# Filters of the first two chunks of each group, issued from other queues than the input spectra

### What is the reference?

```python
def _stu_conv(phi, u, n):
    Vf = jnp.fft.rfft(phi, n=n, axis=0)
    Uf_p = jnp.fft.rfft(u, n=n, axis=1)
    ...
    U_plus = jnp.fft.irfft(Vf[None, :, :, None] * Uf_p[:, :, None, :], n=n, axis=1)[:, :sl]
...
    out = jnp.einsum('btkd,k,kde->bte', U_plus, s, Mpp)
    out = out + jnp.einsum('btkd,k,kde->bte', U_minus, s, Mpm)
...
for i, frac in enumerate((1, 2, 4, 8)):
    xi = x[:, :T // frac]
    si = _stu(xi, sigma, phi, M_u[i], M_phi_plus[i], M_phi_minus[i])
```

### What does the change do?

The filter transfers of the chunks 0 and 1 of every group leave SyncE's program. For group 0, ScalarE issues those of the even pieces and GpSimd those of the odd pieces, with `M` loaded by GpSimd between its two sets. For groups 1 to 3, GpSimd issues all 72 early in the block, after it has zeroed `F`. SyncE issues 6 transfers for such a chunk where it issued 18, and at the start of the block it issues the input spectra ahead of `inv`. TensorE waits on new semaphores for the filters of these chunks. All later chunks are loaded as before.

```diff
+            def load_filters(eng, g, i, s, pars, done):
+                half = g.pieces // 2
+                run = g.segs * VK * 2
+                Fs = F[:, g.n, s].rearrange("p (w z) -> p w z", z=run)
+                for copy, f_part in enumerate((0, 1, 0)):
+                    for ri in range(2):
+                        row = (2 * copy + ri) * g.pieces
+                        at = ...
+                        for par in pars:
+                            eng.dma_start(Fs[row + par:row + g.pieces:2], bass.AP(filt.tensor, at + par * (PLANE + VK * 2), [[VK * 2, half], [F_BIN, g.bins], [1, run]])).then_inc(done, 16)
...
                 @block.sync
...
-                        if first and g.n:
-                            sp.wait_ge(f_zero, g.n)
...
+                        if not first:
+                            load_filters(sp, g, i, s, range(2), u_in[s])
+                        for copy, u_part in enumerate((0, 0, 1)):
                             for ri in range(2):
...
                                 sp.dma_start(U[row:row + g.pieces], ...).then_inc(u_in[s], 16)
-                                for par in range(2):
-                                    ...
-                                    sp.dma_start(Fs[row + par:row + g.pieces:2], ...).then_inc(u_in[s], 16)
...
+                    load(groups[0], 0, 0, True)
+                    load(groups[0], 1, 1, True)
                     sp.dma_start(inv[:].rearrange("p d r -> p (d r)"), dft[:, DFT_N:]).then_inc(inv_in, 16)
                     sp.wait_ge(inv_in, 16)
-                    load(groups[0], 0, 0, True)
-                    load(groups[0], 1, 1, True)
...
                 @block.gpsimd
...
+                    load_filters(pool, groups[0], 0, 0, (1,), f_odd[0])
                     load_matrices(groups[0])
+                    load_filters(pool, groups[0], 1, 1, (1,), f_odd[1])
...
+                    for n in range(1, len(GROUPS)):
+                        pool.wait_ge(f_zero, n)
+                        for s in range(2):
+                            load_filters(pool, groups[n], s, s, range(2), f_others)
...
                 @block.tensor
...
-                            pe.wait_ge(u_in[s], g.loads + (j + 1) * g.per_load)
+                            if isinstance(j, int) and j == 0:
+                                if g.n:
+                                    pe.wait_ge(f_others, 16 * 12 * 2 * (len(GROUPS) - 1))
+                                else:
+                                    pe.wait_ge(f_even[s], 16 * 6)
+                                    pe.wait_ge(f_odd[s], 16 * 6)
+                                pe.wait_ge(u_in[s], g.loads + g.first_load)
+                            else:
+                                pe.wait_ge(u_in[s], g.loads + g.first_load + j * g.per_load)
...
                 @block.scalar
                 def _(act):
+                    load_filters(act, groups[0], 0, 0, (0,), f_even[0])
+                    load_filters(act, groups[0], 1, 1, (0,), f_even[1])
```

More of the change, by code:

```diff
@@ L1372, in program @@
             u_in = [sem("u_in0"), sem("u_in1")]
+            f_even = [sem("f_even0"), sem("f_even1")]
+            f_odd = [sem("f_odd0"), sem("f_odd1")]
+            f_others = sem("f_others")
             c_mm = sem("c_mm")
@@ L1402, in __init__ @@
                     self.per_load = 16 * 18
+                    self.first_load = 16 * 6
                 def z(self):
@@ L1414, in program @@
                 item += g.items
-                loads += g.chunks // 2 * g.per_load
+                loads += g.first_load + (g.chunks // 2 - 1) * g.per_load
             CHUNKS, ITEMS = chunk, item
+            def load_filters(eng, g, i, s, pars, done):
[5 more added lines that the diff above has]
+                        row = (2 * copy + ri) * g.pieces
+                        at = i * (g.bins * F_BIN) + (f_part * F_HL + ri * F_RI + (g.seg0 - half + 8) * (VK * 2))
+                        for par in pars:
+                            eng.dma_start(Fs[row + par:row + g.pieces:2], bass.AP(filt.tensor, at + par * (PLANE + VK * 2), [[VK * 2, half], [F_BIN, g.bins], [1, run]])).then_inc(done, 16)
             with nc.Block() as block:
@@ L1421, in load @@
                     def load(g, i, s, first=False):
-                        if first and g.n == 2:
+                        if first and g.n == 2 and i == 0:
                             sp.wait_ge(c_mm, UNITS * g.chunk)
@@ L1428, in load @@
                             sp.wait_ge(u_zero, 2)
-                        if first and g.n:
-                            sp.wait_ge(f_zero, g.n)
                         half = g.pieces // 2
                         U = area16[:, s * g.slot:s * g.slot + g.bins * PIECE].rearrange("p (w z) -> p w z", z=PIECE)
-                        run = g.segs * VK * 2
-                        Fs = F[:, g.n, s].rearrange("p (w z) -> p w z", z=run)
-                        for copy, (u_part, f_part) in enumerate(((0, 0), (0, 1), (1, 0))):
+                        if not first:
+                            load_filters(sp, g, i, s, range(2), u_in[s])
+                        for copy, u_part in enumerate((0, 0, 1)):
                             for ri in range(2):
@@ L1439, in load @@
                                 sp.dma_start(U[row:row + g.pieces], bass.AP(ufreq.tensor, at, [[PIECE, g.pieces], [U_BIN, g.bins], [1, PIECE]])).then_inc(u_in[s], 16)
-                                for par in range(2):
-                                    at = i * (g.bins * F_BIN) + (f_part * F_HL + ri * F_RI + par * (PLANE + VK * 2) + (g.seg0 - half + 8) * (VK * 2))
-                                    sp.dma_start(Fs[row + par:row + g.pieces:2], bass.AP(filt.tensor, at, [[VK * 2, half], [F_BIN, g.bins], [1, run]])).then_inc(u_in[s], 16)
                     def load_x(t, g):
@@ L1461, in _ @@
                         if g.n != 1 and g.n < 3:
-                            load(groups[g.n + 1], 1, 1)
+                            load(groups[g.n + 1], 1, 1, True)
                         for t in range(g.item // 2, (g.item + g.items) // 2):
@@ L1466, in _ @@
                             sp.wait_ge(u_zero, 4)
-                            load(groups[2], 1, 1)
+                            load(groups[2], 1, 1, True)
                 @block.gpsimd
```

### What does the profiler show before the change?

How to read it: one execution, slowest core, us unless ns; L and a number is a source line. 1 busy time by engine, 2 the same in 40 slices (tenths; PEclk the granted TensorE clock), 3 DMA queues, 4 the chain that set the end, 5 groups by cost and what they waited for, 6 DMA issues and landing times.

```text
span 3089.0 us, 74414 instructions
## 1 busy us (share of the span) xinstructions
PE 2751.8 (89%) x30969; PEld 2199.6 (71%) x30969; DVE 1186.3 (38%) x1908; ACT 948.8 (31%) x1354; POOL 344.3 (11%) x346
## 2 busy tenths in 40 slices
PE   2398899689958977999999999989999987999998
PEld 1277777556644436888888888878888875777887
DVE  4655455867883342222222222222222212222221
ACT  1033333667761342222222222222222211222221
POOL 1543344023300001000000000020000000000000
PEclk9599999999999998999999999999999998999999
DMA  5111111000001453222222222353333332222111
GB/s 186 34 40 40 45 44 38 2 3 3 3 1 67 170 222 92 65 61 63 63 61 65 60 63 61 64 140 55 52 52 53 52 90 47 41 38 72 24 22 33
DMA packets 139942, 184.43 MB, mean 60 GB/s; under 512 B 37813, under 2 KB 83223, under 8 KB 138519
## 3 DMA queue, kind: packets, MB, share of 16 engines
q1 hardware_dynamic: 134871, 164.53, 20.7%
q0 software_dynamic: 4864, 16.78, 1.7%
HBM read 125.60 MB, written 55.64 MB: 59 GB/s over the span
## 4 chain that ended last, share of the span: by engine, by line
PE 53%; SPq 5%; DMA 3%; issue 1%; DVE 0%; ACT 0%; POOL 0%; DVEq 0%; POOLq 0%
PE psZ L1543 40%; PE psC L1523 10%; SPq L1442 4%; PE psZ L1565 3%; DMA F<-filt 2%; SPq L1439 1%; DMA xo<-spill 1%; PE psT L1556 1%; DVE Y L1656 0%; DMA inv<-dft 0%; ACT Y L1612 0%; POOL area L1498 0%; DVE xo L1673 0%; POOL out_x L1494 0%; ACT zT L1629 0%
## 5 line engine op out<-in xcount | busy, mean ns | idle before, releaser
L1543 PE MATMUL psZ<-Y,M 128*128 128x256 f32 x6144 | 1496.6, 387 | 0.0
L1543 PEld LDWEIGHTS psZ<-Y,M 128*128 128x128 f32 x6144 | 1113.0, 191 | 143.5
L1656 DVE COPY Y<-psC 128x1024 f32<-128x1024 f32 x384 | 470.0, 1224 | 1265.7 <-PE psC L1523 1265.7
L1612 ACT ACTIVATE Y<-psC 128x1024 f32<-128x1024 f32 x384 | 392.9, 1023 | 1311.5 <-PE psC L1523 827.4
L1523 PE MATMUL psC<-F,area 128*128 128x64 f16 (+2 forms) x6144 | 476.3, 221 | 70.1 <-DMA F<-filt 58.5
L1523 PEld LDWEIGHTS psC<-F,area 128*128 128x128 f16 (+1 forms) x6144 | 368.1, 99 | 200.9 <-issue 51.0
L1476 POOL DMA_DIRECT2D M<-mats x16 | 8.7, 547 | 1837.9 <-PE psZ L1543 1537.7
L647 ACT ACTIVATE win<-psX 100x1024 f32<-100x1024 f32 x128 | 131.0, 1023 | 219.8 <-PE psX L587 219.8
L758 DVE COPY wide<-psW 100x1024 f32<-100x1024 f32 x128 | 152.4, 1220 | 57.4 <-PE psW L575 57.1
L587 PE MATMUL psX<-weights,strip 128*100 128x128 f32 x1024 | 144.2, 286 | 24.4 <-issue 13.7
L587 PEld LDWEIGHTS psX<-weights,strip 128*100 128x100 f32 x1024 | 115.8, 135 | 38.1 <-issue 23.9
(11 more groups left out here) (197 smaller groups left out, 2107.3 us busy)
## 6 DMA issues: line engine op xcount, KB each, us to landing
area<-ufreq SPq DMA_DIRECT2D x504, 128.0 KB
ufreq<-shared SPq DMA_DIRECT2D x48, 512.0 KB, 3.0
F<-filt SPq DMA_DIRECT2D x576, 24.0 KB
X<-in_x SPq DMA_DIRECT2D x4, 2048.0 KB, 15.3
mats<-mt SPq DMA_DIRECT2D x16, 512.0 KB, 3.3
spill<-X SPq DMA_DIRECT2D x4, 2048.0 KB, 6.3
M<-mats POOLq DMA_DIRECT2D x16, 512.0 KB, 9.1
xo<-spill SPq DMA_DIRECT2D x32, 256.0 KB, 6.0
```

The lines of the kernel that those rows point to most:

```text
L1543: last = nc.tensor.matmul(psZ[:, s, 0:COLS], M[:, kq], bass.AP(Y, first, [[4 * YH, P], [across, 2], [2 * G2, B * g.bins], [1, G2]]), start ...
L1612: nc.scalar.activation(dst, src, ACT.Copy).then_inc(y_out[0], 1)
L1656: nc.vector.tensor_copy(dst, src).then_inc(y_out[1], 1)
```

### What were the times without the change?

| what | value |
|---|---|
| time, median of three | 3086.41 us |
| profiled execution, its own time | 3090.75 us |
| its span | 3089.0 us |
| mean granted TensorE clock | 0.96 |
| TensorE matmuls, busy | 2751.8 us (89%) |
| GpSimd, busy | 344.3 us (11%) |
| chain that ended last: TensorE | 53% |
| chain: issue of transfers by SyncE | 5% |
| chain: transfers | 3% |
| `M` from `mats`, GpSimd's queue, 512 KB each, issue to landing | 9.1 us |
| `xo` from `spill`, SyncE's queue, 256 KB each, issue to landing | 6.0 us |

### What did the forecast say?

The prediction took TensorE to bound the last block, with gains only where it idles around starts and ends of groups. It summed 7 + 14 + 11.5, about 32 us, to 3054 us, range 3043 to 3068.

### Did it help?

The kernel now needs 4.4% more time.

The change made the kernel slower. Six runs take 3222.54 us in the median (3203.09 to 3231.35), six runs of the kernel before, beside them, 3086.23 us (3084.81 to 3091.5). The ratio is 1.0436, with a 95% interval of 1.0406 to 1.0467, about 136 us. The profiled execution took 3231.35 us with a span of 3229.6 us and a mean granted clock of 0.943 (0.96 before).

What follows compares the result with a forecast made beforehand.

Steps and rivals of the forecast that it cites:

- The step that failed: Loops inside the groups: loads keep 18 issues, so their waits stay; no cost or gain was counted.
- The strongest way to a slower kernel: GpSimd's small transfers issue at several us each, second chunk about 25 us later, about 3111 us; chance of slower 0.02.
- First term: Start of the block: `inv` lands near 1167 us, second chunk starts near 1176 instead of 1183.3 us; 7 us saved.
- Second term: Ends of groups 0 and 1: `xo` arrives over 8 us earlier with 12 fewer issues ahead; 14 us saved.
- Third term: Start of group 2: second chunk's load takes six issues, same landing time, chunk starts near 2561.5 us; 11.5 us saved.

### Why was the prediction wrong?

The prediction was 3054 us, about 32 us faster; measured were 3222.5 us, 136 us slower.

The main cause of the measured outcome is the order in which SyncE issues a chunk's transfers inside the loops. The new `load` issues twelve filter transfers and then six input transfers, where the old one issued an input transfer ahead of each pair of filter transfers. With this order alone put into the kernel before, it took 3218.98 us against 3079.86 us, a ratio of 1.0461 (1.0439 to 1.0483). With the old order put back into the changed kernel alone, it took 3072.94 us, 0.9982 (0.9965 to 0.9999) of the kernel before. And with the inputs in front and the filters behind them, the kernel before took 3091.59 us, 12 us more: it is their late start that costs the 139 us, and their standing back to back costs little.

The step that failed. The prediction said that the loads inside the loops keep 18 issues, so their waits stay, and put no cost there. The number of issues is right; the waits followed from something else. The inputs are the large transfers (128 KB each in groups 0 to 2 and 64 KB in group 3, against 3 to 24 KB for filters), and they land long after their issue. In the old order they moved while the filters were being issued. Now the first leaves 9.8 us late in group 1, the last lands 11.2 us after its issue, and a load takes about 23 us where a chunk takes 17.8 us. TensorE waited for inputs 132.9 us in 25 waits, where it had waited 58.5 us for filters in 10; after a wait in group 1 its granted clock stood at the 1.2 GHz level for a few microseconds (8 products in 3.46 us instead of 1.78 us), and matmuls were busy 37.6 us longer in all. Group 0 shows no loss (+2.1 us). I put that down to its transfers, which seem to spread over more DMA engines, as the last section reads from the shares: there the DMA share is down to 0.05 about 5 us after the last input was issued.

The strongest way to a slower kernel that the prediction named was slow issue by GpSimd, several microseconds for a transfer. It did not happen: its 84 filter issues took 0.59 us each in the median, and the kernel with them and the old order lost nothing. The cause that came was not among the ways that the prediction named.

First term, 7 us at the start of the block. With fewer issues by SyncE, `inv` was to land near 1167 us and the second chunk to start near 1176 us instead of 1183.3 us. But `inv` stood behind twelve input transfers and beside 2 MB of `M`, landed 18.8 us after its issue, and held the first product until 1179.4 us, 5.7 us later than before, and 6.9 us later counted from the block's first issue. With `inv` put ahead again (and the old order in the loops) the second chunk came 30.7 us after the block's first issue, against 28.9 us in the kernel before: nothing of the 7 us came. The prediction named the crowding of `M`, `inv` and inputs as a way for this term to miss; no run separates the three.

Second term, 14 us for `xo`. With 12 issues fewer ahead of them, the loads of `xo` were to arrive over 8 us earlier and end two waits, 4.4 and 10.0 us. In the kernel before, 18 issues ran right ahead of them both times. At the end of group 0 it came: the 4.4 us wait vanished, and that stage is 6.3 us shorter. At the end of group 1 it did not: TensorE waited 10.7 us, where it had waited 10.0 us. The issue of `xo` began 2.6 us after the first input of the next group instead of 21.4 us after, but it landed after 29.9 us instead of 10.4 us. From the first input issued to the first `xo` landed is 31.8 us before and 32.5 us after. So the issues did not set that time; transfers did. Ahead in the queue are six inputs of 128 KB, and beside them GpSimd loads 2 MB of `M`, 7.2 us behind the first input in both kernels. In the kernel after, the mean busy share of the 16 DMA engines was 1.06 from 2565 to 2585 us. How much each of the two holds `xo` back was not tried.

Third term, 11.5 us at the start of group 2. The load of the second chunk was to take six issues instead of 18, with the landing after the last issue unchanged, 8.9 us. It was 17.2 us, because the inputs no longer moved during the issue of filters. From the first issue to the landing it was 23.5 us before and 19.2 us after, 4.3 us gained of the 11.5 us. The prediction had named this way to miss too. With the old order back in the loops the products and mixing of group 2 were 13.6 us shorter than in the kernel before, close to the 11.5 us by luck: 3.8 us of it came at the start, the rest from shorter waits in the loop and fewer restarts at the lower clock, which the prediction had as unchanged.

All three terms share one error: the time from issue to landing was read as a constant added to the issue time, while it depends on the bytes that are still moving ahead and beside. It is short when much of the data has moved during a long row of issues, and grows when the same large transfers are issued in less time or last. Without the new order in the loops the split brings 7 us (0.9982), and 14 us with `inv` first (0.9953, 0.9936 to 0.9971), of the 32 us that were forecast.

### What carries over to other kernels?

When issue code is moved into a helper, compare the order of transfers in every caller, above all inside loops: the count of issues can stay while their order costs 4%. Issue the large transfers of a buffer first or spread among the small ones, never last, since the small ones' issue time hides the large ones' flight. And a landing time that is read behind the last issue of a mixed load is what is left over of the large transfers, not a latency to be added to another sequence.

### What did the runs show of the hardware?

How much of the DMA engines the inputs use went with how many partitions one transfer writes. Windows of the kernel after (us, busy of PE, PEld, DVE, ACT, POOL, granted clock, DMA share, GB/s). The first is the start of the block, with inputs, `inv`, filters and `M` in flight. The others lie where mostly input transfers are in flight, in the loops of groups 0 and 1, at the start of group 2 and in the loop of group 3; these transfers write 16, 8, 4 and 2 partitions:

```profile
1165.00:1175.00 10.00, 0.00 (x0) 0.00 (x0) 0.00 (x0) 0.00 (x0) 9.94 (x5) 0.50 1.03 218
1410.00:1414.00 4.00, 4.00 (x24) 3.37 (x23) 1.23 (x1) 0.69 (x2) 0.00 (x0) 1.00 1.05 169
2139.00:2146.00 7.00, 6.17 (x40) 5.01 (x39) 2.42 (x2) 1.02 (x1) 0.00 (x0) 1.00 0.56 71
2630.00:2640.00 10.00, 0.96 (x19) 0.73 (x16) 1.50 (x2) 1.02 (x1) 0.00 (x0) 0.67 0.24 55
3007.00:3016.00 9.00, 6.70 (x59) 5.25 (x56) 2.45 (x2) 1.02 (x1) 0.00 (x0) 1.00 0.15 33
```

The busy share of the 16 engines is 1.05, 0.56, 0.24 and 0.15, close to 16, 8, 4 and 2 engines of 16 (1.00, 0.50, 0.25, 0.125). A queue with much to do thus seems to leave most engines idle in the late groups, and the last of six inputs of 128 KB lands 17 to 19 us after its issue in group 2 against 11 us in group 1. This is read from the shares; no run changed the shape of a transfer. The Trainium skill, "DMA: Bandwidth & Descriptors", section "Why a DMA increments its semaphore by 16 and not by 1", states the rule that fits: a transfer is split over the largest number of engines, up to 16, that divides the slowest dimension of both its access patterns. By that rule the input transfers would run on 16, 8, 4 and 2 engines, and the shares of this trace agree.

The Trainium skill, "DMA: Bandwidth & Descriptors", section "Issuing engines are not separate DMA queues", says that transfers issued from several engines run on the same 16 engines and that this saves only issue time. The start of the block agrees: with SyncE, ScalarE and GpSimd all issuing, the engines were busy to 1.03 of their share, and `inv` of 384 KB took 18.8 us.

In group 0's loop the order of issue changed the DMA share without changing time or bytes. Between 1300 and 1500 us the kernel before shows a share of 0.23 at 61 GB/s, the kernel after 0.38 at 63 GB/s, and the kernel before with inputs first in the loops 0.41 at 64 GB/s. Back-to-back input transfers seem to make each packet's record longer; why was not tried.
